# A two-layer graph network kernel: another test for large counts, the count matrix cleared on ScalarE, the in-degree matmul moved

### What is the reference?

```python
def sage_conv(x, src, dst, Wl, bl, Wr):
    msg = x[src]
    summed = jax.ops.segment_sum(msg, dst, num_segments=N_NODES)
    cnt = jax.ops.segment_sum(jnp.ones((src.shape[0],), x.dtype), dst, num_segments=N_NODES)
    mean = summed / jnp.maximum(cnt, 1.0)[:, None]
    return mean @ Wl.T + bl + x @ Wr.T

h = jnp.maximum(_layernorm(x, axis=-1), 0.0)
h1 = jax.nn.relu(sage_conv(h, src, dst, Wl0, bl0, Wr0))
h2 = jax.nn.relu(sage_conv(h1, src, dst, Wl1, bl1, Wr1))
x = x + h2
# then the message-passing layer
```

### Which lines change?

The test of the flag compares the ends of the full tiles only (FULL instead of ET, and 31 tiles apart instead of 32). AT is cleared by ScalarE in ten pieces instead of by GpSimd in one, and the loads of x move from ScalarE's queue to SyncE's, ahead of the load of Wl0. VectorE sums the columns of tile n+1 behind the sum of tile n, where it summed those of tile n+2 ahead of it, and the first two no longer stand ahead of u_whole. The in-degree matmul stands behind the aggregation.

```diff
...
         at_at = sage.at
         AT = sage("AT", [P, NT, NP], f32)
 
-        AT_r = Part(at_at, 50 * KB)("AT_r", [P, NT, NP], f32r)
         u_at = sage.at
         u_hi = sage("u_hi", [P, NT, D], f32r)
         u_all = Part(u_at, 20 * KB)("u_all", [P, NT, D], f32)
...
                   .then_inc(S["staged"], 16)
 
             sp.wait_ge(S["idx_loaded"], 16 * 8)
+            sp.wait_ge(S["const"], 1)
+            sp.dma_start(xt[:, 0:NT - 1, :], x[0:(NT - 1) * P, :].rearrange("(n p) d -> p n d", p=P))\
+              .then_inc(S["x_loaded"], 16)
+            sp.dma_start(xt[0:LAST, NT - 1, :], x[(NT - 1) * P:N, :]).then_inc(S["x_loaded"], 16)
             stage_weights("Wl0")
             sp.wait_ge(S["x_loaded"], 32)
             for t, a in ((bl0_b, bl0), (bl1_b, bl1), (b1_b, b1), (G_b, run_var), (B_b, beta)):
...
             pool.iota(from_w[:, :], pattern=[[AW, NWA]], base=0, channel_multiplier=0,
                       allow_small_or_imprecise_dtypes=True)
             pool.memset(ones1[:, :], 1.0).then_inc(S["const"], 1)
-            pool.memset(AT[:, :, :], 0.0).then_inc(S["at_zero"], 1)
             pool.iota(iota[:, :], pattern=[[1, P]], base=0, channel_multiplier=0,
                       allow_small_or_imprecise_dtypes=True)
             pool.iota(window[:, :], pattern=[[P, NW]], base=0, channel_multiplier=0,
...
         @block.scalar
         def _(act):
             act.wait_ge(S["const"], 1)
-            act.wait_ge(S["idx_loaded"], 16 * 8)
-            act.dma_start(xt[:, 0:NT - 1, :], x[0:(NT - 1) * P, :].rearrange("(n p) d -> p n d", p=P))\
-               .then_inc(S["x_loaded"], 16)
-            act.dma_start(xt[0:LAST, NT - 1, :], x[(NT - 1) * P:N, :]).then_inc(S["x_loaded"], 16)
+            for s in range(NT):
+                act.activation(AT[:, s, :].bitcast(f32r), ident[:, 1:2].to_broadcast([P, NP]), ACT.Copy, scale=0.0)\
+                   .then_inc(S["at_zero"], 1)
+
             def ln_root(k):
                 act.wait_ge(S["ln_stats"], k + 1)
                 a, b = LN_CHUNKS[k]
...
                 dve.tensor_copy(srcI[:, :], psT[0][:, 256:256 + TC])
 
 
+
                 link(dve.tensor_copy(line[0:1, 0, :], psT[1][0:1, 0:ET]))
-                dve.tensor_tensor(line[0:1, 1, 0:ET - 1], psT[1][0:1, 256:255 + ET], line[0:1, 0, 1:ET], ALU.subtract)
-                link(dve.tensor_tensor(line[0:1, 2, 0:ET - 32], psT[1][0:1, 256:224 + ET], line[0:1, 0, 32:ET],
+                dve.tensor_tensor(line[0:1, 1, 0:FULL - 1], psT[1][0:1, 256:255 + FULL], line[0:1, 0, 1:FULL],
+                                  ALU.subtract)
+                link(dve.tensor_tensor(line[0:1, 2, 0:FULL - 31], psT[1][0:1, 256:225 + FULL], line[0:1, 0, 31:FULL],
                                        ALU.subtract))
-                dve.tensor_reduce(ordered[0:1, 0:1], line[0:1, 1, 0:ET - 1], AX.X, ALU.max)
-                link(dve.tensor_reduce(ordered[0:1, 1:2], line[0:1, 2, 0:ET - 32], AX.X, ALU.max))
+                dve.tensor_reduce(ordered[0:1, 0:1], line[0:1, 1, 0:FULL - 1], AX.X, ALU.max)
+                link(dve.tensor_reduce(ordered[0:1, 1:2], line[0:1, 2, 0:FULL - 31], AX.X, ALU.max))
                 link(dve.tensor_scalar(ordered[0:1, 2:3], ordered[0:1, 0:1], 0.0, None, ALU.is_gt))
                 dve.scalar_tensor_tensor(tab[0:1, 80:81], ordered[0:1, 1:2], 0.0, ordered[0:1, 2:3], ALU.is_ge, ALU.max)
 
...
                 if g:
                     dve.wait_ge(S["a_added"], g)
                 else:
-                    dve.wait_ge(S["at_zero"], 1)
+                    dve.wait_ge(S["at_zero"], NT)
                 if GA * g + GA + 1 > GENERAL_AT:
                     dve.wait_ge(S["one_all"], 1)
                 o = AT[:, :, bass.ds(base, AW)]
...
             for g in range((FULL - GA - 2) // GA + 1, NA):
                 add_counts(g)
             dve.wait_ge(S["a_added"], NA)
-            column_sums(0)
-            column_sums(1)
+
+            exact = dve.value_load(tab[0:1, 80:81], min_val=0, max_val=1)
 
             def u_whole(layer):
 
...
                                           ALU.add)
                 dve.drain().then_inc(S["u_whole"], 1)
 
-            exact = dve.value_load(tab[0:1, 80:81], min_val=0, max_val=1)
             u_whole(0)
+            column_sums(0)
             dve.wait_ge(S["bias_loaded"], 16 * 6)
 
             def sage_sum(layer, n):
...
                 if n < KC:
                     lo_part("Wl1", n)
                 counts_of(n)
-                if n + 2 < NT:
-                    column_sums(n + 2)
                 sage_sum(0, n)
+                if n + 1 < NT:
+                    column_sums(n + 1)
                 if n:
                     lo_part("g", n - 1)
             lo_part("g", NT - 1)
...
                 product(bank[4 + n % 2], nodes(hT, n), weights(f"Wr{layer}"))
                 if n == 0:
                     pe.wait_ge(S["u_whole"], layer + 1)
-                if layer == 0:
-                    pe.wait_ge(S["asum_made"], n + 1)
-                    if n >= 2:
-                        pe.wait_ge(S["cnt_out"], n - 1)
-                    pe.matmul(bank[n % 2][:, 0:1], asum[n % 2], ones1[:, :], start=True, stop=True)\
-                      .then_inc(S["cnt_done"], 1)
                 o = bank[2 + n % 2]
                 with pe.If(exact > 0):
                     for s in range(NT):
...
                     last.then_inc(S["sv_done"], 1)
                 with pe.Else():
                     for s in range(NT):
-                        pe.matmul(o, AT_r[:, s, n * P:(n + 1) * P], u_hi[:, s, :], start=s == 0, stop=False)
-                        last = pe.matmul(o, AT_r[:, s, n * P:(n + 1) * P], u_lo[:, s, :],
+                        pe.matmul(o, AT[:, s, n * P:(n + 1) * P].bitcast(f32r), u_hi[:, s, :], start=s == 0, stop=False)
+                        last = pe.matmul(o, AT[:, s, n * P:(n + 1) * P].bitcast(f32r), u_lo[:, s, :],
                                          start=False, stop=s == NT - 1)
                     last.then_inc(S["sv_done"], 1)
+                if layer == 0:
+                    pe.wait_ge(S["asum_made"], n + 1)
+                    if n >= 2:
+                        pe.wait_ge(S["cnt_out"], n - 1)
+                    pe.matmul(bank[n % 2][:, 0:1], asum[n % 2], ones1[:, :], start=True, stop=True)\
+                      .then_inc(S["cnt_done"], 1)
 
             exact = pe.value_load(tab[0:1, 80:81], min_val=0, max_val=1)
             for n in range(NT):
```

### Where does the old version spend its time?

How to read it: one execution, slowest core, us unless ns; L and a number is a source line. 1 busy time by engine, 2 the same in 40 slices (tenths; PEclk the granted TensorE clock), 3 DMA queues, 4 the chain that set the end, 5 groups by cost and what they waited for, 6 DMA issues and landing times.

```text
span 915.2 us, 10438 instructions
## 1 busy us (share of the span) xinstructions
PE 823.7 (90%) x3461; PEld 580.0 (63%) x3461; DVE 586.8 (64%) x1073; ACT 319.7 (35%) x618; POOL 243.0 (27%) x233
## 2 busy tenths in 40 slices
PE   2467886999999799998979999999999989999995
PEld 1134443555568455555857777777777878888884
DVE  6899996444323422234659999999997453232587
ACT  2452110110012000003338888888885241111210
POOL 5000000000000000002447777777760000044453
PEclk9989997999999999999989999999999999999998
DMA  6111000010001002002868888888880201110243
GB/s 201 24 47 46 1 1 1 1 47 1 0 1 58 28 19 69 24 21 92 299 197 258 262 260 247 252 250 243 248 265 28 69 9 46 47 47 1 81 138 124
DMA packets 56581, 92.69 MB, mean 101 GB/s; under 512 B 6132, under 2 KB 27880, under 8 KB 56526
## 3 DMA queue, kind: packets, MB, share of 16 engines
q0 software_dynamic: 13360, 43.79, 15.6%
q1 hardware_dynamic: 37598, 37.82, 13.4%
q10 hardware_dynamic: 5568, 10.36, 3.2%
HBM read 81.53 MB, written 10.42 MB: 100 GB/s over the span
## 4 chain that ended last, share of the span: by engine, by line
PE 67%; issue 14%; DVE 14%; DVEq 3%; DMA 2%; POOL 1%; ACT 0%; SPq 0%; ACTq 0%; POOLq 0%
PE ps L1234 25%; PE ps L1319 11%; PE ps L1373 5%; PE ps L1375 4%; PE ps L1374 4%; PE ps L1386 4%; PE ps L1387 4%; DVE hot_k L832 3%; PE ps L1459 2%; PE ps L1227 2%; DVE hot_b L831 2%; DVE AT L845 2%; PE ps L1362 2%; DVEq L934 2%; DMA p_table<-va 1%
## 5 line engine op out<-in xcount | busy, mean ns | idle before, releaser
L1319 PE MATMUL ps<-u_all,AT 128*128 128x512 f32 x400 | 179.2, 604 | 4.6 <-DVEq L934 4.6
L452 POOL DMA_INDIRECT gathered<-p_table,srcI x167 | 158.0, 946 | 68.5 <-issue 49.4
L1319 PEld LDWEIGHTS ps<-u_all,AT 128*128 128x128 f32 x400 | 76.6, 194 | 93.8 <-issue 93.1
L439 POOL TENSOR_TENSOR xt<-x,h 128x512 f32<-128x512 f32 x10 | 13.1, 1320 | 425.7 <-ACT h L581 425.7
L945 DVE TENSOR_TENSOR va<-ps,bl_b 128x512 f32<-128x512 f32 x20 | 13.8, 692 | 146.8 <-PE ps L1319 146.8
L998 DVE TENSOR_TENSOR ps<-ps,gathered 128x1024 f32<-128x1024 f32 x84 | 101.9, 1214 | 2.3 <-PE ps L1375 2.3
L1006 DVE SCALAR_TENSOR_TENSOR m_lo<-ps,m_hi 128x1024 fp32r<-128x1024 f32 x84 | 100.6, 1198 | 0.0
L601 ACT ACTIVATE m_hi<-ps 128x1024 fp32r<-128x1024 f32 x84 | 85.4, 1017 | 8.2 <-DVE ps L998 6.9
L1254 PE MATMUL ps<-hot_k,hot_b 128*128 128x320 f16 x166 | 50.6, 334 | 30.1 <-DVE hot_k L832 29.3
L1373 PE MATMUL ps<-W1b_hi,eaT_hi 128*128 128x512 f32 x167 | 73.7, 441 | 0.9 <-DVE m_lo L1006 0.7
L1386 PE MATMUL ps<-m_hi,hot 128*128 128x512 f32 x167 | 66.2, 396 | 0.8 <-DVE m_lo L1006 0.8
(11 more groups left out here) (240 smaller groups left out, 1652.4 us busy)
## 6 DMA issues: line engine op xcount, KB each, us to landing
ea<-in_edge_attr SPq DMA_DIRECT2D x83, 128.0 KB, 4.0
stage<-in_L_gnn_W_hh SPq DMA_DIRECT2D x3, 1024.0 KB, 5.3
stage<-in_L_gnn_W_ih SPq DMA_DIRECT2D x3, 1024.0 KB, 5.4
gathered<-p_table,srcI POOLq DMA_INDIRECT x167, 4.1
h_stash<-h ACTq DMA_DIRECT2D x10, 256.0 KB, 4.6
p_table<-va ACTq DMA_DIRECT2D x10, 256.0 KB, 3.5
xh_stash<-xt SPq DMA_DIRECT2D x10, 256.0 KB, 8.9
te<-h_stash SPq DMA_DIRECT2D x10, 256.0 KB, 2.9
```

What stands on the lines that cost most here:

```text
L452: pool.indirect_dma_start(out=gathered[b][:, j * D:(j + 1) * D], out_offset=None, in_=p_table[:, :], in_offset=bass.IndirectOffsetOnAxis(a ...
L1319: last = pe.matmul(o, AT[:, s, n * P:(n + 1) * P], u_all[:, s, :], start=s == 0, stop=s == NT - 1)
```

### How fast was the old version?

| | before |
|---|---|
| median of 3 runs | 918.04 us (917.89 to 919.01) |
| the profiled execution | 917.12 us, span 915.2 us |
| TensorE matmul busy | 823.7 us (90%) |
| VectorE busy | 586.8 us (64%) |
| ScalarE busy | 319.7 us (35%) |
| GpSimd busy | 243.0 us (27%) |
| shares of the chain that ended last | PE 67%, issue 14%, DVE 14%, DVEq 3% |

### What was predicted before the run?

The prediction took TensorE to bound the two aggregations and VectorE the first 14 us. Gains of 74 (tiles), 12 (first tiles), 13.5 (waits) and 7.5 us (start) sum to 107 us, so 811 us, range 802 to 820 us.

### What happened to the run time?

New time over old: 0.8867, so faster.

The changed kernel takes 814.14 us (median of 4, 812.81 to 815.87) against 918.13 us for the kernel before (median of 4): ratio 0.8867, interval 0.8847 to 0.8887. The profiled execution took 812.81 us, its span is 811.0 us.

A forecast was written before the change was run, and what follows sets the result against it.

The forecast's parts named there:

- The flag from the data: Edge-tile test: sorted edges order the full tiles; the tail tile repeats 126 edges; without it the flag becomes 0.
- The aggregation: Both layers on TensorE: twenty fp32r matmuls take about 4.6 us against 8.69 us; 4.1 us for each of eighteen tiles, 74 us.
- The waits ahead of the layers: Ahead of both aggregations: column sums and u_all additions move off the way in layer 0, additions in layer 1; 9 and 4.5 us.
- the first tile's 10.49 us: Layer 0's first tile after an idle engine: saves 5.9 us without idle time, the same assumed in layer 1; 12 us together.
- The start: First 14 us, VectorE: with clearing on ScalarE, the first cast goes at once, about 7.5 us earlier.
- half of this to be lost: The range's allowance at the start: half of its gain may be lost to ScalarE's clearing.
- 107 us: Whole kernel: forecast total gain, 74 + 12 + 13.5 + 7.5 us, giving 811 us.
- later stages should only shift: Stages after the aggregations: expected only to shift, with no gain or loss counted.
- The forecast's way to a slower kernel: Flag still 1: aggregations stay fp32, late ScalarE clearing delays counts beyond the cast's gain; some 921 us, chance slower 0.01.

### Why was the prediction right?

The forecast was 811 us in a range of 802 to 820 us; 814.14 us were measured.

**The main cause.** The test of the edge tiles now leaves the overlapping tail tile out, the flag reads 0, and both aggregations take the fp32r branch. With the test put back alone in the changed kernel, the time was 908.8 us instead of 814 us (813.8 us in a second measurement, on another chip); with the test alone changed in the old kernel, it was 825.6 us beside 921.8 us, 96.3 us less. So about 95 us hang on the flag and 13 us, on that chip, on all the rest; the two add up to 108 instead of 104 us because the old kernel took 921.8 us there.

**The flag from the data.** That the tail tile repeats 126 edges of its neighbour, so that the old test must find an overlap in sorted edges, was read from the code and held: the fp32 rows with u_all are gone from the trace. The test's two comparisons, of neighbouring tiles and of tiles far apart, were only changed together; that the first of them set the old flag rests on the code, not on a run.

**The aggregation.** For one node tile the forecast took 4.6 us for twenty fp32r matmuls, from the pace of twelve others of that shape (2.75 us). Measured were 4.53 us against 8.69 us. An fp32 matmul appears in the old trace as two passes of 0.43 us, 0.87 us in all, an fp32r one takes 0.227 us: 3.8 times, so that even two fp32r matmuls, for the high and the low part, take about half the time. The Trainium skill (FP8 and Floating Point Precision, section "TensorE Precision Notes") states that true fp32 makes four passes through the array; the trace's 3.8 is near that, if an fp32r matmul is one pass, which no run here shows by itself. Layers 0 and 1 became shorter by 42.7 and 42.4 us from their first aggregation to the work behind them; the forecast had 43 us for each, from 37 us of nine tiles and 5.9 us of the first.

**The waits ahead of the layers.** Ahead of the two aggregations the forecast saved 9 and 4.5 us of waiting; measured were 9.1 us (from the last addition to AT to the first aggregation, 11.7 us to 2.65 us) and 4.4 us. They are not one cause. Layer 0's wait held ten additions for u_all, 6.1 us, and two column sums, 4.6 us; with the column sums and the in-degree matmul put back alone, TensorE again waited 2.46 us and its first tile ran 1.8 us longer, most of it because its clock fell. The forecast counted the wait, and had the clock only in the first tile's 10.49 us.

**The start.** The forecast had VectorE's first cast held by GpSimd's clearing of AT, and 7.5 us to gain by moving the clearing to ScalarE; measured were 7.9 us at the first one-hot. With GpSimd's clearing put back and nothing else, so that x was still loaded early, the first cast took 8.12 us instead of 0.22 us and the time was 820.35 us beside 813.8 us on the same chip. So the clearing's place is the cause, not the earlier load of x. The old cast ended at 13.62 us, 0.08 us behind the end of GpSimd's clearing. The Trainium skill (SBUF — State Buffer, section "Who interferes with whom") states that VectorE and GpSimd share a pair of ports, that a VectorE cast can need it, and that whoever comes first keeps it for the whole instruction; the trace agrees, 8.04 us for a cast of 128 columns. The range of the forecast left room for half of this to be lost, if ScalarE's clearing came late. It did not: the clearing ended 1.9 us before the first addition to AT.

**What the forecast missed.** The moved sums and the shorter tiles brought no new waits (TensorE was busy all of the 72 us from 137 to 209 us), but of 107 us only 104 arrived. The two aggregations gave 85.1 us where 86 were forecast, the waits 13.5 us as forecast, the start 7.9 us for 7.5 us. While AT was filled 0.6 us were lost. From the first h of the message layer to the first fp32r copy of the summed messages 0.5 us more was gained, and behind it 2.2 us were lost, in stages that the change does not touch: "later stages should only shift" was off by that. 1.5 us of it lie at the GRU's start, where the same twelve matmuls take 4.58 us instead of 2.99 us. The other 0.7 us lie behind the first sigmoid of the last gate: 56.6 us to the end before, 57.0 to 58.0 us in the seven other profiles; their cause is open. The windows at the GRU's start, before and then after, in the columns us, busy time of the engines with counts, granted clock, DMA share, GB/s:

```profile
737.00:741.00 4.00, 3.41 (x17) 2.89 (x18) 0.80 (x2) 0.00 (x0) 0.00 (x0) 1.00 0.00 0
```

```profile
631.00:635.00 4.00, 3.86 (x10) 3.09 (x11) 0.00 (x0) 0.00 (x0) 0.00 (x0) 0.59 0.00 0
```

The granted clock was 0.59 after the change and 1.00 before. The change alone does not decide it: from the first copy of the summed messages to the table load ahead of the first sigmoid, the eight profiles took 41.5 to 44.0 us, 43.1 us for the changed kernel and 43.2 us in its second profile, but 41.5 us with the clearing on GpSimd and 41.6 us with the test or the column sums put back. What decides in which execution the clock falls there was not tried and stays open. The forecast's way to a slower kernel, the flag still at 1 for some 921 us, had its price wrong too: with the test put back the flag read 1, and the kernel took 908.8 us beside 921.8 us for the old one, so the rest of the change gained and did not lose.

### What carries over to other kernels?

A run-time flag that guards a fast path should be checked against the data by the trace: the row of the slow branch (here fp32 with u_all) shows that the guard fires on this data, and one padded or overlapping tile in the test is enough for it. Two fp32r matmuls on a split operand took about half the time of one fp32 matmul, and the split was there already. Work that feeds only a later step (column sums, in-degrees) belongs behind the step that TensorE waits for; what it cost here, standing ahead, was the wait and then the slow clock behind the wait.

### What did the runs show of the hardware?

Behind a wait of 2.46 us on TensorE the next tile took 1.8 us longer. With the column sums ahead of the aggregation, the first matmuls after the wait still ran at 0.23 us, then seven at 0.43 us, then 0.23 us again: the clock fell to the lower of its two levels (1.2 GHz instead of 2.4 GHz) while the engine was already busy again. The chain of that kernel shows it:

```profile
136.14 0.23 PE ps L1330
136.37 0.30 PE ps L1329
136.68 0.43 PE ps L1330
...
139.66 0.36 PE ps L1329
140.48 0.24 PE ps L1330
```

The windows show the granted clock, the third column from the end, still full during the wait and halved behind it:

```profile
133.00:135.00 2.00, 0.11 (x1) 0.12 (x2) 1.79 (x2) 0.00 (x0) 0.00 (x0) 1.00 0.00 0
137.00:138.00 1.00, 1.00 (x4) 0.81 (x3) 1.00 (x1) 0.00 (x0) 0.00 (x0) 0.50 0.00 0
```

The old kernel with the test alone changed shows the same behind 2.47 us of idle time: the granted clock was 0.50 from 144 to 147 us. Such a wait need not end so. At the GRU's start TensorE stood idle for 3.54 us before the change, and the next twelve matmuls took 2.99 us at a granted clock of 1.00; after the change it stood idle for 3.53 us, and they took 4.58 us.
